# Reordering the projection, its hand-over to attention, and the loading of the down weights in a fused transformer block

**Trace summary.** The page is one execution under the profiler, slowest core; times in us unless marked ns, Lnnn a source line. Parts: engine busy times, 40 slices in busy tenths (PEclk is TensorE's granted clock), DMA queues, the critical chain, the costliest instruction groups (busy, mean ns, idle before and its releaser), DMA issues.

```text
span 2372.0 us, 48066 instructions
## 1 busy us (share of the span) xinstructions
PE 2271.4 (96%) x20312; PEld 1248.7 (53%) x20405; DVE 1356.7 (57%) x2076; ACT 854.0 (36%) x1370; POOL 637.9 (27%) x489
## 2 busy tenths in 40 slices
PE   6899989999999999999899999999999989999998
PEld 4445557777777764444344444444444434344443
DVE  6644466667777643878766666666666768100100
ACT  3311136677777773334333333333233312000000
POOL 2533332222223221342324334333333200100000
PEclk9999989999999999999999999999999999999999
DMA  4423131211211202223332331322322496614111
GB/s 169 139 90 101 37 122 30 55 47 38 55 46 39 55 13 90 80 81 98 80 80 57 86 81 54 89 75 59 81 69 61 120 235 177 223 36 133 36 36 36
DMA packets 118984, 195.01 MB, mean 82 GB/s; under 512 B 16240, under 2 KB 83568, under 8 KB 115696
## 3 DMA queue, kind: packets, MB, share of 16 engines
q1 hardware_dynamic: 118768, 191.91, 28.5%
HBM read 141.30 MB, written 50.05 MB: 81 GB/s over the span
## 4 chain that ended last, share of the span: by engine, by line
PE 46%; DVE 2%; SPq 2%; DMA 1%; issue 1%; ACT 0%; DVEq 0%; ACTq 0%
PE d_ps L1309 32%; PE d_ps L1336 14%; DVE wos L1666 1%; DVE region L1676 1%; SPq L1199 1%; DMA d_zn<-in_down_sz 1%; SPq L1190 0%; DMA held<-h_rows 0%; DMA h_rows<-d_xin 0%; DVE wos L1653 0%; DVE wos L1650 0%; PE d_ps L1341 0%; SPq L1177 0%; SPq L1201 0%; PE d_ps L1344 0%
## 5 line engine op out<-in xcount | busy, mean ns | idle before, releaser
L167 DVE TENSOR_REDUCE mpart<-b_m 128x4 f32<-128x512 f32 x528 | 328.3, 686 | 165.8 <-PE b_m L154 165.8
L1309 PE MATMUL d_ps<-region,d_wc 128*128 128x512 f16 x1848 | 403.3, 380 | 8.3 <-ACT wos L1442 6.6
L1309 PE MATMUL d_ps<-region,held 128*128 128x512 f16 (+1 forms) x1848 | 382.6, 379 | 0.0
L856 ACT ACTIVATE region<-b_st,k_score 128x512 f32<-128x512 f32 x576 | 350.5, 697 | 87.4 <-PE b_st L800 86.6
L1309 PEld LDWEIGHTS d_ps<-region,d_wc 128*128 128x128 f16 x1848 | 181.0, 98 | 228.2 <-issue 12.8
L1309 PEld LDWEIGHTS d_ps<-region,held 128*128 128x128 f16 (+1 forms) x1848 | 173.8, 99 | 207.0 <-issue 0.4
L819 PE MATMUL b_av<-region,held 128*32 128x128 f32 x4608 | 233.7, 275 | 0.0
L819 PE MATMUL b_av<-region,b_ones 128*32 128x128 f32 x4608 | 231.4, 273 | 0.0
L660 PE MATMUL a_pr<-region 128*128 128x512 f16 x960 | 217.8, 381 | 0.6 <-ACT held L562 0.6
L1687 DVE BATCH_NORM_STATS2 d_o_st<-d_ps 128x6 f32<-128x512 f32 x32 | 20.7, 690 | 311.1 <-PE d_ps L1344 311.1
L962 POOL TENSOR_SCALAR_AFFINE_SELECT region<-region 128x512 f32<-128x512 f32 x128 | 80.7, 636 | 404.1 <-ACT region L856 404.1
(11 more groups left out here) (224 smaller groups left out, 2971.4 us busy)
## 6 DMA issues: line engine op xcount, KB each, us to landing
early<-q_rows SPq DMA_DIRECT2D x48, 256.0 KB, 4.4
h_rows<-d_xin SPq DMA_DIRECT2D x42, 256.0 KB, 2.6
h_rows<-d_x SPq DMA_DIRECT2D x42, 256.0 KB, 3.0
wos<-in_gu_sz SPq DMA_DIRECT2D x40, 256.0 KB, 6.7
d_zn<-in_gu_sz SPq DMA_DIRECT2D x40, 256.0 KB, 6.8
early<-in_x SPq DMA_DIRECT2D x16, 512.0 KB, 6.1
q_rows<-wos SPq DMA_DIRECT2D x64, 128.0 KB
d_xin<-in_x SPq DMA_DIRECT2D x16, 512.0 KB, 4.0
```

Source lines behind the costliest of these rows:

```text
L167: nc.vector.tensor_reduce(K.mpart[:, :, l, s - base(l)], bank.rearrange("p (h c) -> p h c", h=GQ), AX.X, ALU.max)\
L856: nc.scalar.activation(p32[:, G % RING, :], ST[G % ST_RING][:], ACT.Exp, scale=K.k_score[:, place_of(u)[1] // 2:place_of(u)[1] // 2 + 1]). ...
L1309: last = nc.tensor.matmul(bank(e, j)[p:p + w, :], wc[c % 2][:, j, a, k, 0:w], K.X[:, 4 * b:4 * b + 4, FACTOR[j], x, k, :], start=(j in OPE ...
```

**Old kernel.**

| what | us |
|---|---|
| time before, median of 3 runs (2373.55 to 2374.57) | 2374.14 |
| the profiled execution's own time | 2373.75 |
| its span in the trace | 2372.0 |
| TensorE busy | 2271.4 (96%) |
| VectorE busy | 1356.7 (57%) |
| ScalarE busy | 854.0 (36%) |
| GpSimd busy | 637.9 (27%) |
| behind TensorE's last matmul: statistics, ScalarE eviction, VectorE add | 1.31, 1.21, 1.22 |

**Reference program.**

```
x = x + layernorm(attn(layernorm(x)))
x = x + layernorm(ffn(layernorm(x)))

attn: q = x Wq^T (32 heads of 32), k, v = x Wk^T, x Wv^T (8 heads of 32)
      q = q cos + rotate_half(q) sin;  k likewise
      softmax(causal(q k^T / sqrt(32))) v, then Wo
ffn:  W = (nibble - zero) * scale, one scale and zero per 64 inputs
      (silu(x Wg^T) * (x Wu^T)) Wd^T        inner width 2752
```

**Change tried.** In the projection the low halves of weight groups 1 and 2 move from GpSimd to VectorE, group 0 is split in two halves of its chunks, and the orders of VectorE, ScalarE and TensorE change; ScalarE makes the rounded copy of pair k - 1 during pair k. All 48 early score blocks run beside the last five pairs. The last pair's second half is rotated, summed, split and stored inside attention (its PSUM banks are attention's AV banks); constants and a memset move from attention into the projection. In the last phase the first two places of the ring are used twice before the other two are (the third packed group goes into place 0); groups 4 and 5 go into places 2 and 3; the store of the last h stands ahead of some loads. The last token tile's output is computed in two column halves, one after the other, with its eviction, add and store in halves too.

The diff, cut to its core:

```diff
 
+def rotate(nc, dve, K, banks, k, half):
+
+    t0 = k // NPAIR % 2 * TB
+    dve.wait_ge(K.p_mm, 2 * k + half + 1)
+    wait(dve, K.r_lo, k - 1)
+    src = banks[half][:, None, :].broadcast_to([P, 2, TB])
+    nc.vector.tensor_tensor((K.ra, K.rb)[half][:, k % 2, :, :], src, K.tab[:, :, t0:t0 + TB], ALU.mult).then_inc(K.r_mul, 1)
+
+
+def rotated_sums(nc, pool, K, k):
+
+    pool.wait_ge(K.r_mul, 2 * k + 2)
+    for half, op in ((0, ALU.subtract), (1, ALU.add)):
+        nc.gpsimd.tensor_tensor(K.ra[:, k % 2, half, :], K.ra[:, k % 2, half, :], K.rb[:, k % 2, 1 - half, :], op)\
+            .then_inc(K.r_add, 1)
+
+
+def rotated_high(nc, act, K, k):
+
+    act.wait_ge(K.r_add, 2 * k + 2)
+    wait(act, K.r_out[k % 2], 64 * (k // 2))
+    nc.scalar.activation(K.rhl[:, k % 2, :, 0, :], K.ra[:, k % 2, :, :], ACT.Copy).then_inc(K.r_hi, 1)
+
+
+def rotated_low(nc, pool, K, k):
+
+    pool.wait_ge(K.r_hi, k + 1)
+    nc.gpsimd.tensor_tensor(K.rhl[:, k % 2, :, 1, :], K.ra[:, k % 2, :, :], K.rhl[:, k % 2, :, 0, :], ALU.subtract)\
+        .then_inc(K.r_lo, 1)
+
+
+def store_pair(sp, K, k):
+
+    t, j = divmod(k, NPAIR)
+    sp.wait_ge(K.r_lo, k + 1)
+    dram = K.k_dram if j == 0 else K.q_dram
+    row = 0 if j == 0 else (j - 1) * GW
+    for half in range(2):
+        for hl in range(2):
+            dst = dram[hl, row:row + GW, t * TB:(t + 1) * TB]
+            dst = dst.rearrange("(h x d) n -> h x d n", x=2, d=HALF)[:, half, :, :]
+            sp.dma_start(dst, K.rhl[:, k % 2, half, hl, :]).then_inc(K.r_out[k % 2], 16)
+
...
-        PR = [[ps(f"pr{i}{h}", [P, TB], F32) for h in range(2)] for i in range(2)]
+        PR = [[ps(f"pr{h}", [P, TB], F32) for h in range(2)], K.last_pair]
...
-                if k == LAST_PAIR:
-                    sp.wait_ge(K.rows_out, 1)
-                    store_rows(sp, K, 0)
-                store(k, t, j)
+                if k < LAST_PAIR:
+                    store_pair(sp, K, k)
...
+            sp.wait_ge(K.rows_out, 1)
+            store_rows(sp, K, 0)
...
-                pool.wait_ge(w_scaled, g)
+                pool.wait_ge(w_scaled, g - N_EARLY + 1)
...
-                pool.wait_ge(r_mul, 2 * k + 2)
-                for half, op in ((0, ALU.subtract), (1, ALU.add)):
-                    nc.gpsimd.tensor_tensor(ra[:, k % 2, half, :], ra[:, k % 2, half, :], rb[:, k % 2, 1 - half, :], op)\
-                        .then_inc(r_add, 1)
+                if k < LAST_PAIR:
+                    rotated_sums(nc, pool, K, k)
                 if k + 3 < N_GROUPS:
                     low(k + 3)
-                pool.wait_ge(r_hi, k + 1)
-                nc.gpsimd.tensor_tensor(rhl[:, k % 2, :, 1, :], ra[:, k % 2, :, :], rhl[:, k % 2, :, 0, :],
-                                        ALU.subtract).then_inc(r_lo, 1)
+                if k < LAST_PAIR:
+                    rotated_low(nc, pool, K, k)
+                if k == LAST_PAIR:
+                    pool.wait_ge(tr_ok, NT - 1)
+                    pool.wait_ge(K.r_lo, LAST_PAIR)
+                    nc.gpsimd.memset(K.kst[2][96:98, :], MS).then_inc(const_ok, 1)
...
             def weight_low(g):
-                dve.wait_ge(w_hi, g + 1)
-                nc.vector.scalar_tensor_tensor(whl[g][:, 1, :, :], wraw[:, g % 2, :].rearrange("p (c n) -> p c n", c=NC),
-                                               K.sc[:, g:g + 1], whl[g][:, 0, :, :], ALU.mult, ALU.subtract)\
-                    .then_inc(lo_dve, 1)
...
+
+                n = NC // 2 if g == 0 else NC
+                for i, c in enumerate(range(0, NC, n)):
+                    dve.wait_ge(w_hi, g + 2 if g else i + 1)
+                    raw = wraw[:, g % 2, :].rearrange("p (c n) -> p c n", c=NC)[:, c:c + n, :]
+                    nc.vector.scalar_tensor_tensor(whl[g][:, 1, c:c + n, :], raw, K.sc[:, g:g + 1], whl[g][:, 0, c:c + n, :],
+                                                   ALU.mult, ALU.subtract).then_inc(lo_dve, 1)
...
             low(0)
-            statistics(2)
             weight_low(0)
             low(1)
+            statistics(2)
+            greatest(1)
             normalise(2)
-            greatest(1)
             highest(1)
             scales(1, 2, 1)
+            statistics(3)
             low(2)
-            statistics(3)
             normalise(3)
+            weight_low(1)
+            low(3)
             greatest(2)
-            low(3)
             highest(2)
             scales(2, 3, 2)
             for k, t, j in pairs():
                 n = next_tile(k)
                 if n is not None:
                     statistics(n)
+                if k == 0:
+                    weight_low(2)
                 if k + 3 < N_GROUPS + N_WO:
                     greatest(k + 3)
                 if n is not None:
...
                 if k + 3 < N_GROUPS:
                     highest(k + 3)
                     scales(k + 3, k + 4, k + 3)
-                if k == LAST_PAIR:
-                    constants()
                 if k == LAST_PAIR + 1 - NPAIR:
                     dve.wait_ge(const_ok, 11)
-                for G in beside(k):
+                for i, G in enumerate(beside(k)):
                     greatest_of_block(nc, dve, K, MB[G % M_RING], G)
-                if k == LAST_PAIR:
-                    greatest_of_unit(nc, dve, K, 0)
-                rotate(k, t)
+                    if k == LAST_PAIR and i == 1:
+                        constants()
+                    if k == LAST_PAIR and i == 4:
...
+                        rotate(nc, dve, K, PR[k % 2], k, 0)
+                    if G == BB - 1:
+                        greatest_of_unit(nc, dve, K, 0)
+                if k == 0:
+                    dve.wait_ge(tab_in, 16)
+                for half in range(2 if k < LAST_PAIR else 0):
+                    rotate(nc, dve, K, PR[k % 2], k, half)
                 if n is not None:
...
-            for G in range(BESIDE_BLOCKS, EARLY_BLOCKS):
-                greatest_of_block(nc, dve, K, MB[G % M_RING], G)
...
-                nc.scalar.activation(whl[g][:, 0, :, :], raw, ACT.Copy, scale=K.sc[:, g:g + 1]).then_inc(w_hi, 1)
-                if g >= 1:
-                    act.wait_ge(w_hi, g + 1)
+                n = NC // 2 if g == 0 else NC
+                for c in range(0, NC, n):
+                    nc.scalar.activation(whl[g][:, 0, c:c + n, :], raw[:, c:c + n, :], ACT.Copy, scale=K.sc[:, g:g + 1])\
+                        .then_inc(w_hi, 1)
+                if g >= N_EARLY:
+                    act.wait_ge(w_hi, g + 2)
                     nc.scalar.activation(raw, raw, ACT.Copy, scale=K.sc[:, g:g + 1]).then_inc(w_scaled, 1)
...
             deviation(1)
             high(0)
             weight_high(0)
+            high(1)
             deviation(2)
-            high(1)
+            values(0)
+            values(1)
             high(2)
             weight_high(1)
             deviation(3)
-            values(0)
             high(3)
-            values(1)
             values(2)
+            values(3)
             weight_high(2)
-            values(3)
             for k, t, j in pairs():
                 n = next_tile(k)
                 if n is not None:
                     deviation(n)
+                if k > 0:
+                    rotated_high(nc, act, K, k - 1)
+                if n is not None:
+                    high(n)
                 if k + 3 < N_GROUPS:
                     weight_high(k + 3)
-                if k == LAST_PAIR:
-                    act.wait_ge(K.rows_t, 1)
-                    copy_rows(nc, K, VP[0][:])
-                rotated_high(k)
-                if n is not None:
-                    high(n)
                 if j == 4 and t + 1 < NTB:
                     for n in range(4 * t + 4, 4 * t + 8):
                         values(n)
...
+            act.wait_ge(K.rows_t, 1)
+            copy_rows(nc, K, VP[0][:])
+            act.wait_ge(rstd_ok, NT)
+            nc.scalar.activation(sd[:, 0:1], sd[:, 0:1], ACT.Exp).then_inc(std_ok, 1)
...
                 blocks = list(beside(k))
+                places = [16 * i // len(blocks) for i in range(1, len(blocks))] + [15] if blocks else []
                 if k == LAST_PAIR + 1 - NPAIR:
...
                     for c in range(NC):
-                        if (half * NC + c) % 2 == 1 and blocks:
+                        if half * NC + c in places:
                             multiply_for_max(nc, pe, K, MB[blocks[0] % M_RING], blocks.pop(0))
+                        if k == 0 and (half, c) == (0, 2):
+                            broadcast(2)
+                        if k == LAST_PAIR and (half, c) == (1, 4):
+                            pe.wait_ge(K.maug_ok, 1)
+                            pe.wait_ge(sc_ok, N_GROUPS + 1)
+                            turn_rows(nc, K, VP[0][:])
                         for a, b in ((0, 0), (0, 1), (1, 0)):
                             last = nc.tensor.matmul(PR[k % 2][half][:], whl[j + 1][:, a, c, half * P:(half + 1) * P],
```

(140 more changed lines are left out.)

13 lines of the change are left out of this document (4 added, 9 removed).

**Predicted.** TensorE was taken to bound the kernel nearly everywhere, so only its gaps could be won. The terms 9 + 5.5 + 13 + 1.2 = 28.7 us gave 2345 us, 8 in 10 between 2336 and 2358 us.

**Effect.** Run time went down by 1.7%.

The changed kernel takes 2332.3 us (median of 4 runs, 2331.07 to 2334.65) where the kernel before, beside it, takes 2373.85 us (2371.77 to 2374.57): a ratio of 0.9829, 95% interval 0.9818 to 0.9841, so 41.5 us faster. I had forecast 2345 us and a range down to 2336 us; the direction held, the gain was larger than the range allowed. The profiled execution's span fell from 2372.0 to 2330.7 us, by 41.3 us.

A forecast was written before the change was run, and what follows sets the result against it.

The forecast's parts named there:

- the hand-over: From the last pair's end to attention's first matmul, 12.8 us: moving 12 score blocks and the clock would gain 5.5 us.
- the start: First 120 us, where TensorE waits 28.7 us: waits behind weight maxima, low half and evictions should mostly go, 9 us.
- the down weights: Down product: TensorE's waits for a chunk's low half and for h, with slow matmuls after both; 13 of 16 us gained.
- the first wait: Down product: TensorE waits 5.2 us for a chunk's low half; half-clock matmuls after it cost about 3 us.
- the second wait: Down product: TensorE waits 5.3 us for h, whose loads wait for VectorE's end; half-clock matmuls cost about 2 us.
- The tail: End of the kernel: halving the last tile takes half of the statistics and overlaps eviction and add, 1.2 us.
- The way to the other side: Group 3 arrives 10 us late and VectorE limits the start and attention's first units: 2382 us; chance of slower 0.03.

**Why the prediction was right on the direction and wrong on the size.**

**Main cause.** The kernel became 41.5 us faster, ratio 0.9829 (0.9818 to 0.9841), because gaps of TensorE closed in three places: 19.0 us up to pair 15 of the projection, 11.2 us at the hand-over to attention and 11.9 us in the down product, less 1.0 us given back between the last two; the shorter tail adds 0.1 us net. I had forecast 28.7 us: 9 for the start, 5.5 for the hand-over, 13 for the down weights and 1.2 for the end. The largest single item, which I had not singled out, is ScalarE's place in line: with only ScalarE's order in the pairs changed (a pair's rounding moved behind the next pair's start, the token tile split ahead of the weights), the old kernel took 2360.43 us where it took 2374.63 us, 14.2 us of the 41.5, of which 13.6 lie between pair 0 and pair 15. With only that order put back, the new kernel took 2344.91 us.

**How ScalarE's order held TensorE.** In the old order, after a pair, ScalarE first split the next weights, then waited for the pair's rotation on VectorE and GpSimd to round it, and only then split the token tile that TensorE had long transposed. The timeline of the kernel before, from the end of pair 0 to the end of pair 1 (start us, us, engine, line, operation, idle before and its releaser):

```profile
53.46 1.04 PE L630 MATMUL a_xp<-a_ident,early 128*128 128x128 f32 x8
...
55.41 2.01 ACT L555 ACTIVATE region<-early,sc 128x2048 f16<-128x2048 f32 x1 [9.98 <-DVE sc L432]
...
57.45 2.00 ACT L558 ACTIVATE early<-early,sc 128x2048 f32<-128x2048 f32 x1
...
60.44 1.06 ACT L567 ACTIVATE wos<-wos 128x1024 f16<-128x1024 f32 x1 [0.99 <-POOL wos L369]
61.40 1.01 ACT L549 ACTIVATE region<-a_xp 128x1024 f16<-128x1024 f32 x1
62.44 1.22 DVE L407 TENSOR_TENSOR region<-a_xp,region 128x1024 f16<-128x1024 f32 x1 [4.62 <-ACT region L549]
...
65.21 2.28 DVE L413 TENSOR_REDUCE a_own<-early 128x1 f32<-128x2048 f32 x1
...
67.54 0.27 PE L614 MATMUL a_vp<-a_ident,a_own 128*1 128x128 f32 x1 [2.27 <-DVE a_own L413]
```

and of the changed kernel over the same pair:

```profile
49.24 1.04 PE L657 MATMUL a_xp<-a_ident,early 128*128 128x128 f32 x8
...
50.32 1.02 ACT L576 ACTIVATE region<-a_xp 128x1024 f16<-128x1024 f32 x1 [7.49 <-PE a_xp L657]
...
53.53 1.21 DVE L437 TENSOR_TENSOR region<-a_xp,region 128x1024 f16<-128x1024 f32 x1
...
56.29 2.28 DVE L443 TENSOR_REDUCE a_own<-early 128x1 f32<-128x2048 f32 x1
...
60.89 0.27 PE L641 MATMUL a_vp<-a_ident,a_own 128*1 128x128 f32 x1
```

Before, the tile transposed at 53.46 us was split at 61.40 us, 7.9 us later; VectorE stood 4.62 us for it, so its search for the next weights' maximum started at 65.21 us, and TensorE stood 2.27 us behind that. After, the split comes 1.1 us behind the transposes, and TensorE finds the maximum done. The wait that TensorE shows names VectorE; the engine that set it was ScalarE, two steps back. The weights' split ended at 59.45 us and ScalarE then still stood 0.99 us until GpSimd had summed the rotated pair, so by this timeline it was the rounding that set when the token tile's turn came, and the weights ran inside its wait. Whether it would have been enough to put the token tile first and leave the rounding in its own pair, no run shows.

**The term of 9 us for the start was mis-sized: the projection up to pair 15 gave 19.0 us.** I had expected TensorE's waits behind VectorE's weight maxima, the weights' low half and ScalarE's evictions to go mostly, out of 28.7 us of waits in the first 120 us. The step that failed was to count only those waits. They did fall by 8.7 us, to 20.0, close to the 9: the evictions' 3.9 and the low half's 1.9 us went, the maxima's fell from 8.9 to 5.0, and those for a normalised tile rose from 12.0 to 13.0. But work up to pair 5 came 13.2 us earlier: behind the waits matmuls also ran slower (the 48 of pair 2 took 12.2 us before, at a granted clock of 0.89 from 67 to 82 us, and 10.5 us after at 1.00; the value products of the first four token tiles together took 15.3 and 12.8 us). And from pair 5 to pair 15 another 5.8 us came, where the old kernel's list of waits from 120 to 262 us held 5.4 us, 3.0 of it for ScalarE's evictions of values, which stood behind the same rounding, and 1.8 for a normalised tile; with ScalarE's order alone changed, both are gone and 0.6 us is left. I had named ScalarE's rounding as one reason among several, and had not looked beyond 120 us for its effect. Another of my reasons did not quite hold: normalising still meets a weight split of GpSimd in the changed kernel, at 58.67 us, and takes 2.10 us there, but TensorE does not wait for it.

**The hand-over, counted at 5.5 us, gave 11.2 us.** The step that failed was the price of the moved work: I charged the 12 blocks moved beside the pairs with 0.39 us each, and 0.39 us for each of five masks, 6.6 us, because that is what their records show. In a stream each starts 0.22 us after the one before it, which I had noted for a matmul of 512 columns before I made the forecast and did not use. At that step 12 blocks and five masks cost 3.7 us. When the 12 blocks were put back behind the last pair, the pairs became 4.1 us shorter (which also takes the turning of the maxima out of them), and attention's first product came 7.0 us later; the time was 2342.62 us. The other 4.2 of the 11.2 us were not varied alone. The rest of the difference to my sum, read from the two traces: the idle time ahead of attention was 0.4 us and not 1.4, the old last pairs held 1.4 us of waits that I had not counted, and attention's first stretch, now at the full clock, took 1.4 us less (5.84 us from first scores to first product, before 7.21) where I had counted 0.7 for a clock at half over the whole 12 us ahead of attention and 6 us after. It was not half that long: 0.72 of full was granted from 324 to 336 us, and 0.50 from 330 to 342.

The Trainium skill, TensorE: Matmul & The Clock Gate, sections Single matmul latency and Back-to-back issue gap, separates the two figures: (398 + N) / 2.4 ns for one matmul and, as the isolated gap between two, N / 2.4 + 2.5 ns, from which I estimate 379 and 216 ns at 512 columns. For a stream of weight loads and matmuls the second of these sections of the Trainium skill gives about 131 ns at 512 columns. This case's traces agree with the first two figures and not with the last: the commonest groups of recorded 512-column matmuls have means of 379 to 384 ns, and 48 of them, each with a weight load of its own, take 10.52 us, 0.216 us from start to start. The measurement decides.

**The down weights: 13 us counted, 11.9 us found.** The mechanism was right, and it stands without the other parts: with only the down weights' loads and order changed, the old kernel took 2365.4 us, 9.2 us less, and its way to the second block of tokens took 11.1 us less. VectorE's unpacking ended 92.7 us behind the first down matmul instead of 103.9, as I had forecast (over 10 us earlier), and the first wait with its slow matmuls vanished. The step that failed was to remove the second wait, for h, as if it were independent. TensorE came to it 10.3 us earlier as well, so VectorE's 11.2 us, with a loading of h of 23.3 instead of 24.1 us, could shorten it only from 5.3 to 3.8 us. The matmuls behind it were slow again: 72 took 18.6 us, before 17.8, at a granted clock of 0.73 in the first 12 us, before 0.79. The 1.1 us between 13 and 11.9 are less than what this stretch differs by between traces (128.0 us in the old kernel, 125.0 in the one with ScalarE's order alone changed), so the size shows no more than that the term was about right. What is left is the loading itself: it starts when VectorE ends (1960.4 us), and h has landed at 1983.7 us, with a recorded busy share of the DMA engines of 1.08 and 0.94 in the 10 us windows from 1968 to 1988 us, and 337 and 346 GB/s.

**The tail, counted at 1.2 us, gave 1.4 us.** From the last matmul's end to the end of the span 8.34 us became 6.98.

**The way to the other side did not come.** I had feared that a packed group of down weights would arrive late and VectorE become the limit (2382 us, a price that I had not worked out). The fourth packed group (g = 3), now behind the fifth and the store of h, did make VectorE wait, 1.6 us for its data and 3.0 us for its scales, but VectorE was far enough ahead, and TensorE did not wait. At attention's start TensorE waits 1.2 us for VectorE, which now rotates half a pair there (1.22 us at 310.44 us, between its reductions).

**What to carry to other kernels.**

Where an engine runs in program order, ask of each of its instructions what it waits for and who stands behind it: one instruction that waits for a long chain (here a rounding that waits for two other engines) delays everything queued behind it, and the bill appears as a wait for a third engine. Here it went one turn later, behind work that others were waiting for, and the traces show no cost of that. When several stretches have waits, follow each cause through the whole stage and not only through the first window; price matmuls moved into a busy stream by the distance of their starts and not by their recorded length; add to a wait what the matmuls behind it lose; and when two waits lie on one chain, the second shrinks only by what its releaser gains over the engine that waits.

**What the runs showed that I had not expected.**

An operation that only reads and writes one tile of its own can take several times its usual time beside another engine's. VectorE's normalising of a tile, 0.81 us as a rule, took 4.37 us in the kernel before while GpSimd split weights for 4.06 us:

```profile
31.73 4.06 POOL L361 TENSOR_TENSOR region<-early,region 128x2048 f16<-128x2048 f32 x1 [26.00 <-ACT early L558]
...
31.98 4.37 DVE L402 TENSOR_SCALAR early<-early,a_mv,a_rs 128x1024 f32<-128x1024 f32 x1
```

The GpSimd operation ends at 35.79 us, the normalising 0.56 us later. The same holds wherever one of these normalisings starts while GpSimd works, in the first 125 us of every kernel that was run: it ends 0.54 to 0.56 us behind GpSimd's operation, and takes 1.17 to 4.37 us according to when it began (for example at 58.67 us in the changed kernel, 2.10 us, beside an operation from 56.15 to 60.22 us). VectorE's reduction of a weight tile beside that same operation took its usual 2.28 us. The Trainium skill, GPSIMD Engine Reference, section Specifications, lists GpSimd's interfaces to SBUF as shared with VectorE, with contention for VectorE instructions in a two-port mode or with two SBUF inputs. The rows are in line with a shared interface, but no run here varied it alone or shows the mode of the normalising, and how much of the 4.6 us gained ahead of pair 0 comes from moving those splits to VectorE stays open.

A gap of TensorE costs more than its length. With the 12 score blocks put back behind the last pair, TensorE stood 2.27 us for the unit's maxima, and the matmuls of 512 columns behind that were recorded with 0.63 us and started 0.43 us apart, in the changed kernel 0.38 and 0.22 us. The clock granted from 306 to 312 us was 0.72 of full in the one and 1.00 in the other, so for a part of that stretch it was at 1.2 GHz, the lower of its two levels, and not at 2.4.
